# A graph network on one core: the row gathers written out strip by strip, with one ring of eight

### Which function is being tuned?

```python
# L0: a gated pass, then L = 4 attention layers
msg = gate * h[dst] * (cw * mj)[:, None]
agg = segment_sum(msg, src);  tot = segment_sum(mj, src)
for i in range(4):
    Q, K = _ln(h @ Wq[i], ...), _ln(h @ Wk[i], ...)
    score = (Q[src] * K[dst]).sum(-1) + 0.1 * (edge_attr * Q[src][:, :40]).sum(-1) + logm[dst]
    smax = segment_max(score, src)
    es = exp(minimum(score - smax[src], 20.0))
    alpha = es / (segment_sum(es, src)[src] + 1e-10)
    aggi = segment_sum(alpha[:, None] * (h[dst] @ Wm[i]), src)
    ...
# L1: two graph convolutions
agg = segment_sum(x[src], dst);  x = agg @ w_rel + x @ w_root + b
# L2: a second gated pass, as in L0
# L3: a third convolution, with degrees
out = segment_sum(h[src] * norm[:, None], dst) + b
```

### Which lines change?

GpSimd's loop over strips becomes 260 gathers in the program text, for each of 13 passes, and the loop over layers is written out too. Each gather reads its column of the map in place, so the staged copy, its semaphore and VectorE's refills go. All gathered rows lie in rings of eight. Gather k waits until strip k - 8 has been used, where the rings of four waited for k - 4. In the attention layers the weighing pass's gathers may start once the products of the scores pass are done. The buffer of products moves to other memory, and the waits for gathered rows count by eight.

```diff
-        map_a = sb("map_a", [P, NS + 2 * U], I32)
+        map_a = sb("map_a", [P, NS], I32)
-        ids = sb("idx_stage", [P, 2 * U], I32)
...
-        prod2 = edges(prod, 2, WK)
-        prod2g = edges(prod, 2, G)
+        prod2 = edges(x_ring, 2, WK)
+        prod2g = edges(arena[:, scratch_at + 8 * ROWG:main.at], 2, G)
...
         def chunks_landed(ga, k, s):
...
+            s = s % 8
+            return (ga * (NS // 8 + (s < NS % 8)) + 1) * 16 + (k - s) * 2
...
-            def gather(tab, w, pass_no, sp_no, used, base, layer=None, ring=4, used_too=None):
+            def gather(tab, w, map_, used, base, used_too=None):
+
+                for k in range(NS):
+                    if k >= 8:
+                        pool.wait_ge(used, base + k - 7)
+                        if used_too is not None:
+                            pool.wait_ge(used_too, base + k - 7)
+                    o = k % 8
+                    pool.indirect_dma_start(out=arena[:, scratch_at + o * w:scratch_at + (o + 1) * w], out_offset=None, in_=tab,
+                                            in_offset=bass.IndirectOffsetOnAxis(ap=map_[:, k:k + 1], axis=0)).then_inc(gathered[o], 16)
+
+            def spread_stored(sp_no, layer=None):
                 for s in range(4):
                     hold(pool, "pool", (stored_k[s], (sp_no + 1) * (NS // 4 * 16)))
...
-                def step(k, s):
-                    first = isinstance(k, int) and k < U
-                    hold(pool, "pool", (idx_staged, pass_no * NS + U if first else pass_no * NS + k - s % U))
-                    if not first:
-                        hold(pool, "pool", (used, base + k - ring + 1))
-                        if used_too is not None:
-                            hold(pool, "pool", (used_too, base + k - ring + 1))
-                    o = s % ring
-                    pool.indirect_dma_start(out=arena[:, scratch_at + o * w:scratch_at + (o + 1) * w], out_offset=None, in_=tab,
-                                            in_offset=bass.IndirectOffsetOnAxis(ap=ids[:, s:s + 1], axis=0)).then_inc(gathered[o], 16)
-                walk(nc, pool, NS, [(0, step)])
...
             def layer(l):
-                gather(ed_k, ROW, l * 2 + 1, l + 1, at["prod"], l * NS, l)
-                gather(ed_h, ROW, l * 2 + 2, l + 1, at["ph"], l * NS, l, used_too=at["pd"])
...
+                spread_stored(l + 1, l)
+                gather(ed_k, ROW, map_a, at["prod"], l * NS)
+                hold(pool, "pool", (at["prod"], l * NS + NS))
+                gather(ed_h, ROW, map_a, at["ph"], l * NS, used_too=at["pd"])
...
-            gather(ed_k, ROW, GA_C1, SP_C1, sc_done, HS_C1 * NS, ring=8)
+            spread_stored(SP_C1)
+            gather(ed_k, ROW, map_b, sc_done, HS_C1 * NS)
...
-            def next_ids(map_, k, s):
-
-                if s % U or (isinstance(k, int) and k < U):
-                    return
-                o = (s + U) % (2 * U)
-                dve.tensor_copy(ids[:, o:o + U], map_[:, bass.ds(k + U, U)]).then_inc(idx_staged, U)
...
                 def there(k, s):
                     dve.wait_ge(gathered[s % 8], chunks_landed(ga, k, s))
-                    next_ids(map_b, k, s)
```

More of the change, by code:

```diff
@@ L196, in build @@
         rows = main(4 * ROWG)
-        prod = main(2 * ROW)
+        main(2 * ROW)
         stage = arena[:, scratch_at:scratch_at + 4 * 2 * ROW]
@@ L212, in build @@
         nn_a, nn_b, nn_c, nn_d = (sb(f"nn_{c}", [P, NB]) for c in "abcd")
-        map_a = sb("map_a", [P, NS + 2 * U], I32)
-        map_b = sb("map_b", [P, NS + 2 * U], I32)
+        map_a = sb("map_a", [P, NS], I32)
+        map_b = sb("map_b", [P, NS], I32)
         blk_a = sb("block_a", [1, NS], I32)
         blk_b = sb("block_b", [1, NS], I32)
-        ids = sb("idx_stage", [P, 2 * U], I32)
         small = sb("small", [P, 128])
@@ L333, in build @@
         hn4 = hot_n.rearrange("p (s c) -> p s c", s=4)
-        rows4 = edges(rows, 4, WK)
-        rows4g = edges(rows, 4, WG)
+        rows8g = edges(arena[:, scratch_at:], 8, WG)
         edge4 = edge.rearrange("p (s c) -> p s c", s=4)
         edge4g = edges(edge, 4, WK)
-        prod2 = edges(prod, 2, WK)
-        prod2g = edges(prod, 2, G)
+        prod2 = edges(x_ring, 2, WK)
+        prod2g = edges(arena[:, scratch_at + 8 * ROWG:main.at], 2, G)
         x0, x1, x2 = (edges(x_ring[:, o * ROW:], n, WK) for o, n in ((0, 4), (4, 2), (6, 2)))
@@ L387, in build @@
         part_made, rest_made = sem("table_part_made"), sem("table_rest_made")
-        idx_staged = sem("idx_staged")
         kb_loaded = [sem(f"kb_loaded{s}") for s in range(4)]
@@ L462, in build @@
         GA_C1, GA_C2, GA_G2, GA_C3 = 1 + 2 * L, 2 + 2 * L, 3 + 2 * L, 4 + 2 * L
-        CONVS = (GA_C1, GA_C2, GA_C3)
         HS_C1, HS_C2, HS_G2, HS_C3 = 1 + L, 2 + L, 3 + L, 4 + L
@@ L699, in gather @@
                         hold(pool, "pool", (stored_h[s], (layer + 1) * (NS // 4 * 16)))
-                def step(k, s):
-                    first = isinstance(k, int) and k < U
-                    hold(pool, "pool", (idx_staged, pass_no * NS + U if first else pass_no * NS + k - s % U))
-                    if not first:
-                        hold(pool, "pool", (used, base + k - ring + 1))
-                        if used_too is not None:
-                            hold(pool, "pool", (used_too, base + k - ring + 1))
-                    o = s % ring
-                    pool.indirect_dma_start(out=arena[:, scratch_at + o * w:scratch_at + (o + 1) * w], out_offset=None, in_=tab,
-                                            in_offset=bass.IndirectOffsetOnAxis(ap=ids[:, s:s + 1], axis=0)).then_inc(gathered[o], 16)
-                walk(nc, pool, NS, [(0, step)])
-            gather(ed_g, ROWG, 0, 0, gt["mj"], 0)
-            def layer(l):
-                gather(ed_k, ROW, l * 2 + 1, l + 1, at["prod"], l * NS, l)
-                gather(ed_h, ROW, l * 2 + 2, l + 1, at["ph"], l * NS, l, used_too=at["pd"])
-            with pool.Fori(0, L - 1) as l:
+            spread_stored(0)
+            gather(ed_g, ROWG, map_a, gt["mj"], 0)
+            def layer(l):
+                spread_stored(l + 1, l)
+                gather(ed_k, ROW, map_a, at["prod"], l * NS)
+                hold(pool, "pool", (at["prod"], l * NS + NS))
+                gather(ed_h, ROW, map_a, at["ph"], l * NS, used_too=at["pd"])
+            for l in range(L):
                 layer(l)
-            layer(L - 1)
-            gather(ed_k, ROW, GA_C1, SP_C1, sc_done, HS_C1 * NS, ring=8)
-            gather(ed_k, ROW, GA_C2, SP_C2, sc_done, HS_C2 * NS, ring=8)
+            spread_stored(SP_C1)
+            gather(ed_k, ROW, map_b, sc_done, HS_C1 * NS)
+            spread_stored(SP_C2)
+            gather(ed_k, ROW, map_b, sc_done, HS_C2 * NS)
             pool.wait_ge(acc_done, (HS_C2 + 1) * NS)
             gather_emb(a["L2_gnn_emb"])
-            gather(ed_g, ROWG, GA_G2, SP_G2, gt["mj"], NS)
-            gather(ed_k, ROW, GA_C3, SP_C3, sc_done, HS_C3 * NS, ring=8)
+            spread_stored(SP_G2)
+            gather(ed_g, ROWG, map_a, gt["mj"], NS)
+            spread_stored(SP_C3)
+            gather(ed_k, ROW, map_b, sc_done, HS_C3 * NS)
         @block.scalar
@@ L902, in mj @@
                 def mj(k, s):
-                    act.wait_ge(gathered[s % 4], chunks_landed((0, GA_G2)[c], k, s))
+                    act.wait_ge(gathered[s % 8], chunks_landed((0, GA_G2)[c], k, s))
                     wait(act, sc_done, (0, HS_G2)[c] * NS + k - 3)
                     act.wait_ge(gt["msg"], c * NS + k + 1)
-                    act.activation(x0[:, s % 4, :, H], rows4g[:, s % 4, :, H], ACT.Copy).then_inc(gt["mj"], 1)
+                    act.activation(x0[:, s % 4, :, H], rows8g[:, s % 8, :, H], ACT.Copy).then_inc(gt["mj"], 1)
                 walk(nc, act, NS, [(1, mj), (0, raised)])
@@ L942, in weigh @@
                     r = s % 2
-                    act.wait_ge(gathered[s % 4], landed(l * 2 + 2, k, s, 4))
+                    act.wait_ge(gathered[s % 8], chunks_landed(l * 2 + 2, k, s))
                     wait(act, sc_done, (l + 1) * NS + k - 3)
@@ L946, in weigh @@
                     for j in range(WA):
-                        last = act.activation(x0[:, s % 4, j, :], rows4[:, s % 4, j, :], ACT.Copy, scale=pr[:, r * C8 + j:r * C8 + j + 1])
+                        last = act.activation(x0[:, s % 4, j, :], rows8[:, s % 8, j, :], ACT.Copy, scale=pr[:, r * C8 + j:r * C8 + j + 1])
                     last.then_inc(at["ph"], 1)
@@ L1517, in _ @@
                 do(dve.tensor_scalar(map_[:, 0:NS], mf, float(NULL), None, ALU.add))
-                do(dve.memset(map_[:, NS:NS + 2 * U], 0))
                 dve.sem_inc(maps_ready, 1)
@@ L1682, in ones_col, with begin @@
                 do(dve.memset(dst[:, :, 1:3], 0.0))
[L1684 to L1688, removed]
-            def next_ids(map_, k, s):
-                if s % U or (isinstance(k, int) and k < U):
-                    return
```

(39 more changed lines are left out.)

### Where does the old version spend its time?

One profiled execution on the slowest core, in us unless ns is written; L12 is line 12 of the kernel. 1 busy time (PEld: TensorE's weight loads), 2 busy tenths in 40 slices (PEclk: granted clock), 3 DMA queues, 4 the chain that ended last, 5 costly groups with the idle time before them and its releaser, 6 DMA issues.

```text
span 17790.3 us, 657525 instructions
## 1 busy us (share of the span) xinstructions
PE 12901.1 (73%) x194380; PEld 10828.7 (61%) x194381; DVE 13368.4 (75%) x33058; ACT 7498.0 (42%) x22660; POOL 5758.3 (32%) x5353
## 2 busy tenths in 40 slices
PE   2899999517446887688778887788766575577665
PEld 1677777516445776677666766677665464466554
DVE  4677777557888897779867996789779575579865
ACT  0333333014444556555665556555653020057410
POOL 0777777350220133203330233113420403303123
PEclk9999999999556755595558555775555565685555
DMA  9222222626885898579875888589867534369644
GB/s 346 51 54 55 54 54 55 49 56 222 215 215 178 242 220 233 170 256 219 224 236 191 228 216 245 179 242 221 241 202 233 143 127 143 101 242 314 203 141 127
DMA packets 3886546, 3176.82 MB, mean 179 GB/s; under 512 B 2472821, under 2 KB 3258775, under 8 KB 3886351
## 3 DMA queue, kind: packets, MB, share of 16 engines
q1 hardware_dynamic: 2883486, 1490.02, 31.8%
q0 software_dynamic: 364096, 862.51, 17.7%
q10 hardware_dynamic: 638768, 821.84, 12.8%
HBM read 2026.60 MB, written 1144.88 MB: 178 GB/s over the span
## 4 chain that ended last, share of the span: by engine, by line
PE 41%; issue 10%; DVE 9%; DMA 3%; another core or an unknown queue 2%; DVEq 2%; ACT 1%; ACTq 0%; SPq 0%; POOLq 0%; POOL 0%
PE ps L1180 13%; PE ps L1216 9%; PE ps L1201 8%; PE ps L1240 6%; PE ps L1257 4%; DMA arena<-chunk_gated,idx_stage 3%; DVE arena L1732 2%; PE ps L1233 1%; DVE arena L1748 1%; DVE arena L1543 1%; DVEq L105 1%; DVE arena L1718 1%; PE ps L1132 0%; DMA arena<-key_rows_a 0%
## 5 line engine op out<-in xcount | busy, mean ns | idle before, releaser
L1216 PE MATMUL ps<-arena 128*128 128x49 bf16 x56160 | 2773.2, 217 | 1559.3 <-DVE arena L1748 1160.5
L709 POOL DMA_INDIRECT arena<-chunk_keys,idx_stage x1820 | 1736.8, 954 | 6627.7 <-DVE arena L1801 1933.1
L1180 PE MATMUL ps<-arena 128*128 x56160 | 3123.0, 209 | 812.0 <-DVE arena L1718 402.7
L1216 PEld LDWEIGHTS ps<-arena 128*128 128x128 fp8e4 x56160 | 2467.5, 118 | 1771.0 <-issue 1711.8
L1180 PEld LDWEIGHTS ps<-arena 128*128 128x128 bf16 x56160 | 2675.4, 103 | 1259.9 <-issue 1110.3
L1201 PE MATMUL ps<-arena 128*128 x37440 | 1935.4, 209 | 998.5 <-DVE arena L1718 474.8
L1718 DVE TENSOR_SCALAR arena<-arena,iota_row 128x1024 bf16<-128x1024 uint8 x2600 | 1988.0, 765 | 833.0 <-PE ps L1180 814.3
L877 ACT ACTIVATE arena<-ps 128x392 f32<-128x392 f32 (+1 forms) x3900 | 1711.3, 481 | 1815.3 <-PE ps L1180 1797.9
L1201 PEld LDWEIGHTS ps<-arena 128*128 128x128 bf16 x37440 | 1671.6, 113 | 1314.2 <-issue 1228.4
L682 POOL DMA_INDIRECT edge_records<-arena x1600 | 1977.1, 1236 | 694.5 <-issue 459.3
L1732 DVE TENSOR_TENSOR arena<-arena 128x392 f32<-128x392 f32 x2340 | 1322.8, 565 | 919.1 <-PE ps L1216 464.5
(11 more groups left out here) (312 smaller groups left out, 18899.5 us busy)
## 6 DMA issues: line engine op xcount, KB each, us to landing
arena<-node_hot_a SPq DMA_DIRECT2D x2340, 256.0 KB
chunk_keys<-arena ACTq DMA_DIRECT2D x1820, 196.0 KB, 1.9
chunk_rows<-arena ACTq DMA_DIRECT2D x1040, 196.0 KB, 2.1
arena<-edge_hot_a SPq DMA_DIRECT2D x1560, 128.0 KB
chunk_gated<-arena ACTq DMA_DIRECT2D x520, 324.0 KB, 2.2
arena<-edge_records SPq DMA_DIRECT2D x1040, 160.0 KB
arena<-edge_records SPq DMA_DIRECT2D x520, 196.0 KB
arena<-edge_hot_b SPq DMA_DIRECT2D x780, 128.0 KB
```

The lines of the kernel that those rows point to most:

```text
L709: pool.indirect_dma_start(out=arena[:, scratch_at + o * w:scratch_at + (o + 1) * w], out_offset=None, in_=tab, in_offset=bass.IndirectOffs ...
L1180: last = pe.matmul(psv[:, 2 * r + j // tpb, (j % tpb) * w:(j % tpb + 1) * w], ht4[:, s, j * P:(j + 1) * P], tab_d[:, bass.ds(b * (3 * 2 * ...
L1216: last = pe.matmul(psv[:, bank + r, 0:WK], he4j[:, s % 4, j, :], low_part(i, s, j), start=j == 0 and i == 0, stop=j == C8 - 1 and i == 2)
```

### How fast was the old version?

| | |
|---|---|
| measured time | 17863.45 us, median of 2 runs (17862.49 to 17864.41) |
| profiled execution | 17792.0 us, its span 17790.3 us |
| busy | PE 12901.1 us (73%), DVE 13368.4 (75%), ACT 7498.0 (42%), POOL 5758.3 (32%) |
| DMA | 3176.82 MB, mean 179 GB/s |
| POOL indirect gathers, L709 | chunk_keys x1820, 944 ns median; chunk_rows x1040; chunk_gated x520 |
| DVE copies into the staged map, L1695 | x832 |
| chain that ended last | PE 41%, issue 10%, DVE 9%, DMA 3% |

### What did the forecast say?

Each pass has its own limit; the convolutions and the second gated pass are limited by the gathers. Savings of 685, 40 and about 40 us sum to 765 from 17863, giving 17100 us, range 16950 to 17380.

### What happened to the run time?

Run time went down by 3.4%.

The kernel takes 17249.36 us (median of 2 runs, 17234.39 to 17264.34), where it took 17863.45 us: 0.9656 of the time before, with a 95% interval of 0.9615 to 0.9698, or 614 us less. The profiled execution after has a span of 17262.6 us.

The account below looks back on a forecast made before the run.

Parts of the forecast that it names:

- The main cause: Convolutions: gathers wait for VectorE's copy of four map entries; without it a strip falls from 2.33 to 1.45 us, 685 us.
- a round of landing, VectorE and TensorE of about 8 us: Convolutions: this round spreads over eight strips once the copy is gone, instead of the four of today's 9.3 us.
- The step of the sum that failed in size: Three convolutions: 1.45 us a strip instead of 2.33, over 780 strips, 685 us less.
- the forecast's new limit, VectorE: Convolutions: VectorE sets the pace near 1.3 us a strip once the copy is gone; 1.45 us was taken.
- the 40 us given to it: Second gated pass: a ring of eight hides the 6.10 us landings, DMA share already 1.10; 0.15 us x 260 strips.
- Attention gained more than forecast: Attention: one 0.17 us copy fewer every four strips and earlier first weighing rows, about 40 us over eight passes.
- The rivals: Strongest way to the other side: convolutions stay at 2.2 us a strip and attention slows, about 17970 us.
- GpSimd with its queues: Convolutions: GpSimd's written-out gathers, or the DMA queues behind them, become the pace, 2.2 us a strip.
- The deeper queues: Attention passes: contention from gathers running ahead costs 0.1 us in each of 2080 strips.
- The three parts: Savings of 685 us in convolutions, 40 in the second gated pass and about 40 in attention, 765 in all.

### Why was the prediction right in its direction and range, and where it missed?

**The main cause was the one named.** The forecast said that the three convolutions were held by the staging of the gather's map, four entries at a time, so that gathers came in groups and not as soon as a row buffer was free. This was so. With entries staged singly and eight strips ahead in the kernel before, staged copies and GpSimd's loop kept, a convolution's gathers took 475 us instead of 597, and the kernel 0.9798 of its time. With only the old wait put back into the changed kernel they went from 440 us to 522 to 565, and the kernel from 0.9656 to 0.9825. In the profiled executions of the change itself, whose spans differ by 528 us, the convolutions give 468. Work taken off VectorE was not it: with all copies put back and nobody waiting for them the kernel took 0.9677.

The remaining quarter of the convolutions' gain was not isolated. In the kernel before a staged copy ended at 14007.70 and the first of the gathers that needed it began at 14008.67, 0.97 us later; with the wait put back in written-out code, a subtraction that ended at 14751.87 was followed by its gather at 14752.65, 0.78 us later. Part of it may be the steps of GpSimd's loop, but that is argued and not shown.

**What the groups of four paid for was read wrongly.** The forecast took VectorE's pause of over 4 us for the landing of the rows gathered from 14008.67, and counted a round of landing, VectorE and TensorE of about 8 us. The kernel before, in the first convolution:

```profile
14003.03 0.94 POOL L709 DMA_INDIRECT arena<-chunk_keys,idx_stage  x1 [0.30 <-issue]
...
14007.63 0.57 DVE L1732 TENSOR_TENSOR arena<-arena 128x392 f32<-128x392 f32 x1
...
14009.07 2.10 PE L1216 MATMUL ps<-arena 128*128 128x49 bf16 x43 [0.42 <-DVE arena L1737]
...
14009.92 0.94 POOL L709 DMA_INDIRECT arena<-chunk_keys,idx_stage  x1 [0.30 <-issue]
14011.17 0.94 POOL L709 DMA_INDIRECT arena<-chunk_keys,idx_stage  x1 [0.30 <-issue]
...
14012.42 0.95 POOL L709 DMA_INDIRECT arena<-chunk_keys,idx_stage  x1 [0.31 <-issue]
14014.42 0.57 DVE L1732 TENSOR_TENSOR arena<-arena 128x392 f32<-128x392 f32 x1 [4.31 <-remote]
```

The four gathers from 14008.67 on fetch for the fourth to seventh strip behind the one that VectorE begins at 14007.63. The rows of the strip at 14014.42 came with the group before, whose last gather is the one at 14003.03, and by the trace's semaphore records they had landed by 14004.87. The profile names no engine for this wait ("remote"), but what came at 14014.33 was TensorE's signal, the semaphore update that tells that a strip's sum is done, for the strip begun at 14007.63, whose matmuls had started at 14009.07. It is so throughout: in each convolution 64 of VectorE's 65 waits of over 1 us, 262 of 266 us, ended within 0.2 us of a signal of TensorE, and by the recorded landing signals the rows had been there for a median of 9.4 to 9.5 us. A gather's landing was shorter than was thought. The Trainium skill says in "Perfetto Trace Analysis", section "DMA Instruction — SWDGE (GPSIMD)", that the profiler's end of such an instruction is the end of descriptor generation and not of the data movement; the trace agrees: the gather at 14003.03 ended on GpSimd at 14003.97, and its last landing signal came at 14006.02. From the start of a gather to its last landing signal the median is 3.16 us, over the 67 gathers of the first convolution whose signals are all on record.

**The step of the sum that failed in size is the new pace of a convolution.** The forecast took VectorE's distance between strips inside a group, 1.31 us, as the pace to come, and allowed 1.45 us. It came out at 1.69, so the convolutions gave 468 us and not 685. The distance was measured in a burst, and the burst ran between two groups of gathers, from 14004.91 to 14008.83, where no gather was being issued until 14008.67. That matters by the traces. In the kernel after, 19 strips of the three convolutions had no gather running on GpSimd around their last matmul, and TensorE's signal came 0.23 us after that matmul's start each time; 734 strips had one running, and the median was 0.96 us. In the old kernel with entries staged singly it was 371 strips with a median of 0.25 us and none over 0.31, against 385 with a median of 1.30. Beside a group of four gathers the signal took 5.26 us from the first matmul (14009.07 to 14014.33), in the burst before it 1.17 (14006.29 to 14007.46).

The extra time accounts for the miss. In the kernel after, two strips form a loop: signal, 0.09 us, two subtractions with 0.03 between them (1.17), 0.22 us, 0.95 us from the first matmul to the last, 0.96 us to the signal. That is 3.39 us, or 1.70 a strip. With 0.23 us at its end it would be 1.33 us a strip, an estimate from the same figures and near the forecast's 1.31. It also fits what did not help. Each gather waits for a signal, and if the next signal waits for the gather, the pace is the sum of the two, 0.26 and about 1.4 us, whatever the rings and the arithmetic are. With all rings widened a convolution took 429 us, with half of the subtractions left out besides 436, with half of the gathered bytes left out 435, and with a third of the matmuls left out 420. So the forecast's new limit, VectorE, was wrong: the limit by these traces is the loop between GpSimd's gather and TensorE's signal. That a running gather holds the signal back is argued from when the two occur. No run moved the gathers away from the matmuls, and why it would be so stays open.

**The second gated pass gained less than the 40 us given to it.** Its gathers went from 760.3 to 752.0 us. The landings of 6 us did leave the chain of waits, as forecast, but eight activations of 1.92 us on ScalarE took their place, at the same DMA share of 1.10. The new wait was worth nearly what the old one was. With rings of four put back the pass took 763.3 us, so the deeper ring itself gave 11 us.

**Attention gained more than forecast.** Four layers lost 118 us where the forecast gave them about 40. In the first layer the time from the first gather of the scores pass to the first of the weighing pass went from 753.3 to 744.2 us. With the copies put back it was 749.8, so the copies are worth 5.6 us of it and the earlier first rows at most 3.5. The larger part lies behind: from there to the first gather of the next layer it took 1174.5 us before and 1151.1 after, 23 us a layer. The rings of eight are no part of it: with rings of four put back the kernel took 0.9628 of the time before, and the weighing pass 597.7 us where it had been 624.9. Neither are the copies: with them back the pass took 594.9. GpSimd's written-out code, the moved product buffer and the new arithmetic of the waits are left; they were not told apart.

**The rivals did not come as they were put.** GpSimd with its queues was to hold the convolutions at 2.2 us a strip; they ran at 1.69, although its gathers grew from 0.946 to 1.221 us. But the gather stands in the loop above, so this rival was nearer to the new limit than the VectorE pace of the forecast. The deeper queues cost the attention passes nothing that can be seen.

The errors have opposite signs: 217 us too much in the convolutions, 32 too much in the second gated pass, 78 too little in attention. The three parts came to 594 us where 765 were forecast; the measured change of the medians is 614. That it fell inside the range owes something to luck, as the range was built on a wrong wait and a wrong limit.

### What carries over to other kernels?

A ring is as deep as the shallowest thing that a transfer needs: eight row buffers did the work of four to seven, because the indices came four at a time and only after the current four had begun. Look for the staging of indices, flags or descriptors when a pass runs in bursts as long as the staging's step. Count the distance inside a burst as a lower bound of the new pace, not as the pace: here the burst ran while no gather was being issued, and the steady pass has a gather beside every strip.

Before a wait is called a landing, look up which transfer the waiting strip needs and when that one was issued. Here the rows had been there for 9 us, and the waiting engine's own line in the profile named TensorE in part of the cases.

When a wait is removed from a pass in which another engine is nearly full (VectorE was busy 90% of the second gated pass), expect the gain only down to the next chain: give it the difference between the two, and look for that chain in the timeline rather than in the busy shares.

### What did the runs show that was not expected?

- A gather took 1.22 us on GpSimd in the convolutions of the kernel after, and 0.947 us as soon as the other rings were wider, with the same instructions and a pace within 2%. From its start to TensorE's next signal it was 1.43 us in the one and 1.40 in the other. The gathers of the attention passes took 0.944 to 0.947 us in both. What lengthens it was not found.
- TensorE's signal for a strip came 0.23 us after the start of its last matmul when no gather was being issued, and 0.96 to 1.30 us after it (medians of two kernels) when one was; beside a group of four, in the case shown above, it was 4.3 us.
- Leaving out a third of TensorE's matmuls, half of VectorE's subtractions or half of the gathered bytes moved a pass of 429 us by -9, +7 and +6 us.
- The deeper ring in attention did not pay at all: first gather to first gather of a layer took 1895.3 us with eight and 1889.0 us with four.
